# Stores of three kinds of image pass moved to the sync queue, and VectorE's slot reordered in the middle passes

## What was changed

In all three kinds of image pass the DMA issues that store `X`, `h` and `tok` leave ScalarE's sequence for the sync engine's, behind its loads, each with waits for the same semaphores. The sync engine runs some more turns at the end and waits for the last stores. In the middle passes the steps in VectorE's slot are put in another order.

```diff
@@ first_pass, sync @@
+                def store_x(q):
+                    if q.exists:
+                        sp.wait_ge(f_act, q.n * FA + FA)
+                        sp.wait_ge(f_dve, q.n * FD + FD)
+                        for e in range(2):
+                            sp.dma_start(T["X"][q.n][:, 6 * e:6 * e + 6, :],
+                                         xq[64 * e:64 * e + ROWS, q.parity, :, :].rearrange("p s (k n) -> p (s k) n", k=3)).then_inc(x_stored[q.parity], 16)
+
+                def store_h(q):
+                    if q.exists:
+                        sp.wait_ge(ln_made, q.n * GROUPS + GROUPS)
+                        sp.dma_start(hdst[q.n], hout[:, q.parity, :]).then_inc(h_stored[q.parity], 16)
                 def body(q):
                     load_in(q + 1)
                     load_weights(sp, T, 0, q)
-                quad_times(sp, body, last=QUADS)
+                    store_x(q + -4)
+                    store_h(q + -3)
+
+                quad_times(sp, body, last=QUADS + 4)
...
@@ first_pass, scalar @@
                         evacuate(act, copy, f_act, 0, q, s)
-                        if s == 1:
-                            store_x(q + -2)
                         affine(*q.back(s, 3))
-                        if s == 3:
-                            store_h(q + -1)
@@ middle_pass, sync @@
                 def body(q):
                     load_in(q)
                     load_y(q + 1)
                     load_weights(sp, T, layer + 1, q)
-                quad_times(sp, body, last=QUADS)
+                    store_x(q + -3)
+                    store_h(q + -2)
+
+                quad_times(sp, body, last=QUADS + 3)
...
@@ middle_pass, vector @@
                 def body(q):
                     for s in range(GROUPS):
+                        normalise(*q.back(s, 2))
                         shift_up(*q.back(s, 4))
                         scale(*q.back(s, 3))
-                        normalise(*q.back(s, 2))
+                        sums(q, s)
                         f_copies(q, s)
-                        sums(q, s)
@@ middle_pass, scalar @@
                         evacuate(act, copy, f_act, 0, q, s)
-                        if s == 1:
-                            store_x(q + -2)
                         hout_copy(*q.back(s, 6))
-                        if s == 6:
-                            store_h(q + -1)
@@ final_pass, sync @@
                     load_in(q)
                     load_y(q + 1)
+                    store_out(q + -2)
@@ final_pass, scalar @@
                         gelu2(*q.back(s, 5), 1)
-                        if s == 7:
-                            store_out(q + -1)
```

More of the change, by code:

```diff
@@ L296, in body @@
                     load_weights(sp, T, 0, q)
-                quad_times(sp, body, last=QUADS)
+                    store_x(q + -4)
+                    store_h(q + -3)
+                quad_times(sp, body, last=QUADS + 4)
+                for p in range(2):
+                    sp.wait_ge(h_stored[p], 16 * QUADS // 2)
+                    sp.wait_ge(x_stored[p], 32 * QUADS // 2)
             @blk.gpsimd
@@ L399, in z_copy @@
                         copy(xt[0:96, q.parity, :, :], turnp[0:96, :].rearrange("p (b n) -> p b n", b=4)).then_inc(z_copied, 1)
[L401 to L412, removed]
                 def body(q):
@@ L428, in _ @@
                 quad_times(act, body)
-                for p in range(2):
-                    act.wait_ge(h_stored[p], 16 * QUADS // 2)
-                    act.wait_ge(x_stored[p], 32 * QUADS // 2)
             @blk.tensor
@@ L642, in load_y, with store_x, store_h @@
                         sp.dma_start(yq[:, q.parity, :, :], T["Y"][q.n]).then_inc(y_loaded[q.parity], 16)
+                def store_x(q):
+                    if q.exists:
+                        sp.wait_ge(f_act, q.n * FA + FA)
+                        sp.wait_ge(f_dve, q.n * FD + FD)
+                        for e in range(2):
+                            sp.dma_start(T["X"][q.n][:, 6 * e:6 * e + 6, :],
+                                         xq[64 * e:64 * e + ROWS, q.parity, :, :].rearrange("p s (k n) -> p (s k) n", k=3)).then_inc(x_stored[q.parity], 16)
+                def store_h(q):
+                    if q.exists:
+                        sp.wait_ge(hout_copied, q.n * GROUPS + GROUPS)
+                        sp.dma_start(hdst[q.n], hout[:, q.parity, :]).then_inc(h_stored[q.parity], 16)
                 def body(q):
@@ L761, in z_copy @@
                              zbank[:, :].rearrange("p (b n) -> p b n", b=4)).then_inc(z_copied, 1)
[L763 to L774, removed]
                 def body(q):
@@ L972, in load_y, with store_out @@
                         sp.dma_start(yq[:, q.parity, :, :], T["Y"][q.n]).then_inc(y_loaded[q.parity], 16)
+                def store_out(q):
+                    if q.exists:
+                        wait(sp, out_biased, (q.n + 1) * (GROUPS // 2))
+                        dst = T["tok"][q.n].rearrange("i (g t r n) -> r i g t n", g=4, t=4, r=2)
+                        for r in range(2):
+                            for pair in range(2):
+                                at = 32 * (2 * r + pair)
+                                sp.dma_start(dst[r][2 * pair:2 * pair + 2],
+                                              o1[at:at + 2, q.parity, :, :].rearrange("p g (t n) -> p g t n", t=4)).then_inc(out_stored[q.parity], 16)
                 def body(q):
@@ L976, in body @@
                     load_y(q + 1)
-                quad_times(sp, body, last=QUADS)
+                    store_out(q + -2)
+                quad_times(sp, body, last=QUADS + 2)
+                for p in range(2):
+                    sp.wait_ge(out_stored[p], 64 * QUADS // 2)
             @blk.gpsimd
@@ L1096, in gelu2 @@
                         act.activation(g2[:, (n // 2) % 2, 2 * (g % 2) + pair, :], late[:, :], ACT.Gelu, bias=b2[:, 0:1]).then_inc(fc2_gelu, 1)
[L1098 to L1106, removed]
                 def body(q):
@@ L1120, in _ @@
                 quad_times(act, body)
-                for p in range(2):
-                    act.wait_ge(out_stored[p], 64 * QUADS // 2)
             @blk.tensor
```

## The program it belongs to

```python
def spectral_conv(x, w1, w2):
    x_ft = jnp.fft.rfft2(x)
    out_ft = out_ft.at[:, :, :M1, :M2].set(jnp.einsum('bixy,ioxy->boxy', x_ft[:, :, :M1, :M2], w1))
    out_ft = out_ft.at[:, :, -M1:, :M2].set(jnp.einsum('bixy,ioxy->boxy', x_ft[:, :, -M1:, :M2], w2))
    return jnp.fft.irfft2(out_ft, s=(h, w))
h = layer_norm(x @ fc0_w + fc0_b, ln0_g, ln0_b)
for i in range(4):
    h = layer_norm(spectral_conv(h, w1, w2) + conv(h), ln_g[i], ln_b[i])
    if i < 3:
        h = gelu(h)
h = gelu(h @ fc1_w + fc1_b)
h = gelu(h @ fc2_w + fc2_b)
h = h @ fc3_w + fc3_b
```

## Where the time went without the edit

| | |
|---|---|
| median of three runs | 12,689.28 us |
| profiled execution, its own time | 12,687.44 us |
| its span | 12,685.6 us |
| busy, whole span | PE 93%, DVE 75%, ACT 67%, POOL 36% |
| 2,500 to 3,000 us, in a middle pass | PE 472.5, DVE 386.3, ACT 334.9, POOL 419.2 us; granted clock 1.00 |
| `root` of the three middle passes (L663) | 768 times, 2,410.1 us |
| `root` of the first pass (L312) | 256 times, 737.1 us, 67.7 us idle before |
| stores of `h` from ScalarE's queue | 64, 2,048 KB each |
| loads of `h` on the sync queue | 64, 2,048 KB each, 11.2 and 12.2 us to landing |
| stores of `X` from ScalarE's queue | 256, 144 KB each, 2.5 us to landing |

### Its profile

How to read it: one execution, slowest core, us unless ns; L and a number is a source line. 1 busy time by engine, 2 the same in 40 slices (tenths; PEclk the granted TensorE clock), 3 DMA queues, 4 the chain that set the end, 5 groups by cost and what they waited for, 6 DMA issues and landing times. The chain is left out here.

```text
span 12685.6 us, 206433 instructions
## 1 busy us (share of the span) xinstructions
PE 11852.7 (93%) x63008; PEld 7445.4 (59%) x63008; DVE 9470.4 (75%) x22777; ACT 8494.0 (67%) x17701; POOL 4572.3 (36%) x3372
## 2 busy tenths in 40 slices
PE   9979997998899799999699679999999999999999
PEld 5556666666666544444588545555555555555555
DVE  7767776777677555555788468888888888888887
ACT  6646664665566366666699557777777777777776
POOL 8957884785788344444000011111111111111110
PEclk9989998999899799999899889999999999999999
DMA  3264546546454611110000320000000000000000
GB/s 107 108 136 153 163 156 149 167 163 158 148 169 154 124 54 48 48 48 31 8 1 0 117 50 7 14 8 14 7 14 8 14 8 14 7 14 8 8 7 13
DMA packets 869059, 831.55 MB, mean 66 GB/s; under 512 B 619216, under 2 KB 813520, under 8 KB 830544
## 3 DMA queue, kind: packets, MB, share of 16 engines
q1 hardware_dynamic: 471696, 472.62, 12.7%
q10 hardware_dynamic: 396288, 346.06, 9.1%
HBM read 449.17 MB, written 369.43 MB: 65 GB/s over the span
## 5 line engine op out<-in xcount | busy, mean ns | idle before, releaser
L2263 PE MATMUL ff_kvp<-ff_w,ff_table 128*128 128x512 f32 x8192 | 4220.9, 597 | 0.3 <-ACT ff_kvt L2150 0.2
L2184 ACT ACTIVATE ff_e<-ff_sump,ff_minus 128x512 f32<-128x512 f32 x4096 | 2813.1, 687 | 1269.0 <-PE ff_sump L2255 1255.9
L2100 DVE SCALAR_TENSOR_TENSOR ff_w<-ff_sump,ff_e 128x512 f32<-128x512 f32 x4096 | 2789.8, 684 | 654.2 <-ACT ff_e L2184 611.7
L2255 PE MATMUL ff_sump<-ff_zt,ff_pick 128*128 128x512 f32 x4096 | 3212.1, 784 | 2.4 <-DVE ff_w L2100 1.3
L663 POOL TENSOR_TENSOR p_rstd<-p_ssq,p_power 128x16 f32<-128x16 f32 x768 | 2410.1, 3157 | 571.3 <-DVE p_ssq L685 571.3
L2263 PEld LDWEIGHTS ff_kvp<-ff_w,ff_table 128*128 128x128 f32 x8192 | 1435.6, 190 | 715.7 <-issue 595.0
L2255 PEld LDWEIGHTS ff_sump<-ff_zt,ff_pick 128*128 128x128 f32 x4096 | 776.2, 190 | 1065.6 <-issue 746.6
L992 POOL TENSOR_TENSOR p_rstd<-p_ssq,p_power 128x16 f32<-128x16 f32 x256 | 744.0, 2906 | 931.4 <-DVE p_ssq L1051 931.4
L835 PEld LDWEIGHTS p_acc<-p_wconv,p_hin 128*128 128x128 f32 x6144 | 764.8, 196 | 439.6 <-issue 439.4
L2018 POOL TENSOR_TENSOR ff_nthr<-ff_minus,ff_thr 128x1 f32<-128x1 f32 x512 | 97.0, 189 | 2424.1 <-DVE ff_thr L2091 2424.1
L835 PE MATMUL p_acc<-p_wconv,p_hin 128*128 128x128 f32 x6144 | 892.4, 289 | 0.0
(11 more groups left out here) (267 smaller groups left out, 23094.8 us busy)
## 6 DMA issues: line engine op xcount, KB each, us to landing
h_odd<-p_hout ACTq DMA_DIRECT2D x64, 2048.0 KB, 6.3
p_hin<-h_odd SPq DMA_DIRECT2D x64, 2048.0 KB, 12.2
h_even<-p_hout ACTq DMA_DIRECT2D x64, 2048.0 KB
p_hin<-h_even SPq DMA_DIRECT2D x64, 2048.0 KB, 11.2
spectrum_in<-p_xq ACTq DMA_DIRECT2D x256, 144.0 KB, 2.5
m_xi<-spectrum_in SPq DMA_DIRECT2D x48, 768.0 KB, 9.9
spectrum_out<-m_yo ACTq DMA_DIRECT2D x48, 768.0 KB, 9.4
p_yq<-spectrum_out SPq DMA_DIRECT2D x128, 288.0 KB, 12.9
```

The source lines that it names most:

```text
L2100: dve.scalar_tensor_tensor(out=w[:, c % 4, :], in0=sump[c % 3][:, :], scalar=0.0, in1=e[:, c % 4, :], op0=ALU.is_ge, op1=ALU.mult).then_in ...
L2184: act.activation(e[:, c % 4, :], sump[c % 3][:, :], ACT.Exp, bias=minus8[:, 0:1]).then_inc(exped, 1)
L2255: pe.matmul(sump[c % 3][:, :], pick[:, place % 2, c % 8, :], zt[:, b.parity, place, :], start=True, stop=True).then_inc(summed, 1)
L2263: pe.matmul(kvp[:, :], table[:, b.u, c, :], w[:, c % 4, :], start=(c == 0), stop=(c == KCH - 1)).then_inc(kv_made, 1)
```

## Measured

New time over old: 0.978, so faster.

The changed kernel takes 12,416.38 us (median of four runs, 12,402.76 to 12,417.32) against 12,693.37 us beside it: 0.978 of the time, 95% interval 0.9764 to 0.9797, or 277 us less. The prediction was 12,554 us with a range down to 12,485, so the direction was right and the size was half of what came.

What follows compares the result with a forecast made beforehand. The prediction took TensorE to bound the image passes. From 12,689 us it subtracted 117 us for the middle passes and 18 us for the first pass, giving 12,554 us, with a range of 12,485 to 12,640 us.

Steps and rivals of the forecast that it cites:

- What bounds the passes and which wait stands before it: Middle passes: TensorE, busy 472.5 of 500 us, is the bound and idles mostly for VectorE's normalisation, 137.9 us in all.
- The size of that term: Middle passes: normalisation straight behind the copy ends about 1.8 us earlier; 85% of the 137.9 us wait, 117 us, is won.
- The sums ahead of the copies start the roots earlier: Middle passes, VectorE: sums move into time spent waiting for TensorE, so the roots start earlier; no separate gain counted.
- The stores behind the loads "should hold nobody": Sync queue: stores issued behind the loads have most of a quad to land, so they delay no engine; no cost counted.
- The first pass: First pass: without the X store's issue ahead of ScalarE's affine step, about 0.75 us a quad is won; 18 us taken.
- the cut for GpSimd: First pass: GpSimd, at 23.0 us of 25.0, may keep a few us, so 24 us became 18 us.
- The final pass: Final pass: TensorE does not wait for ScalarE, so no gain was counted.
- The way to the other side: Middle quads: copies 0.69 us later hold TensorE's transforms, costing 265 us, ending at 12,819 us; slower by over 0.2%: 0.06.

## Review

### Why the prediction found the direction and half of the gain

The main cause of the measured 277 us lies in the middle passes, 220 us of the 271 us between the two profiled spans: about 145 us from VectorE's order in all quads and about 75 us from a stall in 24 of the 96 quads, which the prediction did not have at all. In those quads ScalarE was held by its own issue of the `X` stores while a load of mixing weights moved.

- **What bounds the passes and which wait stands before it: right.** It said that TensorE is the bound and idles for VectorE's normalisation, because that stands behind copy, sums, shift and scale. The wait fell from 137.9 to 5.0 us. With the normalisation early and the copies ahead of the sums again the kernel took 12,416.08 us, the same as with the whole change, so the place of the normalisation alone brings the order's gain.
- **The size of that term: 117 us said, about 145 us measured.** With the stores on the sync queue in both, the old order takes 3,142.9 us in the middle passes and the new one 2,998.4 us. (With the stores on ScalarE and no stall in either it was 3,152.6 us, the weight loads put off, and 2,993.3 us, which is 159 us.) The prediction took 85% of the 137.9 us of idle time; at least all of it came back, and a quad went from 29.8 to 28.2 us. GpSimd, at 8 roots of 2.90 us a quad, had room.
- **The sums ahead of the copies start the roots earlier: true, and worth nothing.** Without it the normalisation waited 96.2 us for the root and not 6.3 us, but TensorE waited 5.4 us for the normalisation, against 5.0 us.
- **The stores behind the loads "should hold nobody": right. What they held before was the step that failed: their cost in the middle passes was put at nothing, without a reason.** The prediction took a steady stretch for the whole pass and counted a gain from moving the stores in the first pass alone. In eight quads of each middle pass, those in which the sync queue also loads a piece of the next mixing weights, ScalarE's issue of the two `X` stores took about 3.7 us and not 0.82 us, TensorE stood about 2 us, and in 16 of the 24 its granted clock then fell to 1.2 GHz for 3.4 or 6.8 us. Those quads were 31.3 to 34.2 us long and not 29.8. With the stores alone moved, the middle passes were 75.5 us shorter; with only the weight loads put off by half a quad, 65.8 us shorter (12,619.44 us in all). A view of all quads' lengths, or of the waits in a second stretch, would have shown it.
- **Both halves of the change remove that stall.** VectorE's new order alone gave 230 us and the stores on the sync queue alone 116 us, together 69 us more than the whole. With the order alone the `X` stores are issued 10.54 us after the load of `h` and not 11.55 us, which is 0.8 to 1.1 us before the first weight packet moves, and the issue costs 0.82 us again. When they were put a slot later with the new order, at 12.16 us, with the packets already moving, the issue took 3.3 to 4.6 us in all 24 weight quads and the kernel 12,497.03 us, 37 us more. So the new order got rid of the stall by its timing, not by removing its cause; the stores on the sync queue remove it whatever the timing.
- **The first pass: 18 us said, 28.7 us measured.** The mechanism was right: the store issues stood ahead of ScalarE's affine step, and TensorE's wait for that step went from 14.8 to 0.2 us in 400 us. The term was too small in both its parts: a quad went from 24.9 to 24.0 us, about 0.9 us and not 0.75, and the cut for GpSimd was not needed; it was busy for 386.2 of 400 us, and TensorE, for 392.4 us, still set the pace.
- **The final pass: right at nothing** (1,644.9 and 1,646.3 us).
- **The way to the other side**, copies held by late sums, did not come: in the stretch from 1,180 to 1,440 us of the changed kernel TensorE was busy for 260.00 of 260 us.
- **About 23 us lie outside the sum and are not explained in full.** Between the middle and final passes 9.4 us came free, and behind the last root of the final pass 12.4 us. Of the 12.4 us, 4.8 us lie before the first matmul of the attention and 7.1 us inside the attention, which the change does not touch: from its first matmul to its last it took 981.1 or 981.2 us in the three kernels with the stores on the sync queue and 988.0 to 988.3 us in the five with the stores on ScalarE. The granted clock does not tell them apart: in the 220 us from the last root of the final pass it was 0.73 or 0.74 in the first kind, and 0.70 to 0.74 in the second. The cause stays open.

### What to carry to other kernels

Before a gain is summed from the waits of one stretch, list the length of every turn of the loop: the turns that differ (here those with an extra load on another queue) can hold half of the gain, and two changes that seem independent can both remove the same stall. In a sequence that feeds a busy TensorE, a DMA issue is not a fixed cost: keep it off the compute engines, or keep it out of the stretches in which another queue's large packets move. In an engine's slot, put first what the bottleneck waits for, and let steps with slack wait for it.

### What the runs showed of the hardware

- **An issue that waits for another queue's packets.** Two stores of 144 KB cost ScalarE's queue 0.82 us to issue, and 3.3 to 4.7 us when they were issued while the sync queue's 576 KB of weights moved in packets of 18 KB. On the sync queue itself, behind those weights and 9 us after their issue, the same two stores cost 0.80 us. The Trainium skill, page "DMA: Bandwidth & Descriptors", section "Issuing engines are not separate DMA queues", says that DMAs run on the same 16 engines whoever starts them and that the time to initiate one is "usually small relative to the DMA itself"; here an issue that met the other queue's weight packets was longer than the 2.5 us in which such a store usually lands. What in the issue waits, no run shows.
- **A microsecond decides it.** Begun 10.54 us after the 2 MB load of `h` the issue was short, begun 11.55 us after it long, in all weight quads. In the first case the first of the 18 KB packets started 0.7 to 1.1 us behind the start of the issue, in the second 0.3 us ahead of it to 0.1 us behind.
- **The root on GpSimd depends on what VectorE runs as it starts.** It took 3.13 us in the median where shift and scale follow the sums (in the kernel before, with the stores alone moved and with the weight loads put off) and 2.90 us in every kernel with the new order, where a copy or the normalisation follows:

```profile
L663 POOL TENSOR_TENSOR p_rstd<-p_ssq,p_power x768: 2894/3128/3329, 965.2 to 4183.6; 128x16 f32<-128x16 f32 x192
```

```profile
L679 POOL TENSOR_TENSOR p_rstd<-p_ssq,p_power x768: 2897/2902/2908, 934.2 to 3932.6; 128x16 f32<-128x16 f32 x192
```

  The numbers behind the name are the shortest, the median and the longest in ns, of the kernel before and of the changed one. The Trainium skill, page "GPSIMD Engine Reference", section "Specifications", says that the engine shares its SBUF interfaces with VectorE and contends with instructions that have two SBUF inputs. The trace agrees at the start of the root alone. Shift and scale have two such inputs, the copy has none and the normalisation one. In the kernel before, 750 of the 768 roots began while a shift or a scale was running, and took 3.13 us in the median; the 18 others took 2.89 to 2.91 us. In the changed kernel none began so, but 761 had a shift or a scale start behind them and run beside them, and took 2.90 us all the same, and shift and scale still took 0.68 us. It cost no time here, since TensorE did not wait for the root.
- **A short stand costs more than its length.** After the 1.97 us for which TensorE stood in the weight quad shown, the eight matmuls of L835 took 2.07 us and not 1.16 us, at a granted clock of 0.50. The 16 weight quads of the kernel before in which the clock fell were 3.4 us longer than a steady quad, behind stands of 2.0 us on average; the 8 in which it did not were 1.8 us longer, behind stands of 1.8 us.
